# Last layernorm of a sandwich block: sums by accumulating outputs, squares on ScalarE, residual adds on VectorE

### What does this kernel compute?

```python
x = x + _layernorm(attn_block(_layernorm(x)))        # Mamba2-like scan beside an MLP
v = _layernorm(x)                                    # normed_x
sh = silu(v @ sw1.T) * (v @ sw2.T) @ sw3.T           # shared expert
y = sum over the 2 chosen experts of comb * (silu(v @ w1.T) * (v @ w2.T)) @ w3.T
x = x + _layernorm(y + sh)                           # the stage that the change touches
# _layernorm: (a - mean) / sqrt(var + 1e-5) over 256 columns; x is 4096 rows x 256, float32
```

### Which lines change?

The mean comes from a sum that VectorE's second product leaves in `sm5`, the variance from squares that ScalarE adds up in `sq5`. ScalarE squares all four tiles of a group and then norms the group before it. GpSimd computes the scales in eight small operations instead of four. The adds to `xa` go from GpSimd to VectorE, placed two groups later. `acc` has 12 buffers instead of 8, the scales three sets instead of two, `xa` loses four spare tiles, and a buffer of `yl` is free after the square instead of after the product.

```diff
-        xa = sb("xa", [P, NT + CH, DM])
+        xa = sb("xa", [P, NT, DM])
...
-                    sp.wait_ge(mixed, s + 1)
+                    sp.wait_ge(sq_done, s + 1)
                     load_late(s + YL)
...
-                    dve.scalar_tensor_tensor(acc[:, k, :], yl[:, k, DM:], cw[:, 1, t:t + 1], acc[:, k, :],
-                                             ALU.mult, ALU.add).then_inc(mixed, 1)
-                for s in pair:
-                    dve.wait_ge(mixed, s + 1)
-                    rc.mark(dve.bn_stats(st5[:, s % YL, :], acc[:, s % YL, :]))
-                rc.wait()
-                for s in pair:
-                    dve.bn_aggr(mv5[:, s % YL, :], st5[:, s % YL, :]).then_inc(mv_done, 1)
+                    dve.scalar_tensor_tensor(acc[:, q, :], yl[:, k, DM:], cw[:, 1, t:t + 1], acc[:, q, :],
+                                             ALU.mult, ALU.add, accum_out=sm5[:, q:q + 1]).then_inc(mixed, 1)
+
+            def last_adds(g):
+                for s in range(g * CH, (g + 1) * CH):
+                    t = late_tile(s)
+                    dve.wait_ge(nrm_ready, s + 1)
+                    dve.tensor_tensor(xa[:, t, :], xa[:, t, :], acc[:, s % AL, :], ALU.add).then_inc(out_ready, 1)
...
             mix(2)
             mix(3)
+            last_adds(0)
             mix(4)
             gate_sh(6, 1)
             gate_sh(6, 2)
             mix(5)
             gate_sh(7, 0)
+            last_adds(1)
             mix(6)
             mix(7)
             gate_sh(7, 1)
             gate_sh(7, 2)
-            for u in range(8, NT // 2):
-                mix(u)
+            for g in range(4, NT // CH):
+                last_adds(g - 2)
+                mix(2 * g)
+                mix(2 * g + 1)
+            last_adds(NT // CH - 2)
+            last_adds(NT // CH - 1)
...
+            def square(s):
+                act.wait_ge(mixed, s + 1)
+                act.activation(yl[:, s % YL, 0:DM], acc[:, s % AL, :], ACT.Square, accum_out=sq5[:, s % AL:s % AL + 1]).then_inc(sq_done, 1)

             silu_sh(5, 0)
             silu_sh(5, 1)
             silu_sh(6, 0)
-            norm_four(0)
+            square(0)
+            square(1)
+            square(2)
+            square(3)
             silu_sh(6, 1)
-            norm_four(1)
-            silu_sh(7, 0)
-            norm_four(2)
-            silu_sh(7, 1)
-            for g in range(3, NT // CH):
-                norm_four(g)
+            for g in range(1, NT // CH):
+                for u in range(CH):
+                    square(g * CH + u)
+                    if g == 1 and u == 1:
+                        norm_four(0)
+                if g == 2:
+                    silu_sh(7, 0)
+                    norm_four(1)
+                    silu_sh(7, 1)
+                elif g > 2:
+                    norm_four(g - 1)
+            norm_four(NT // CH - 1)
...
+                e5.mark(pool.tensor_scalar(mean, sm5[:, four], 1.0 / DM, 0.0, ALU.mult, ALU.add))
+                e5.link(pool.tensor_scalar(var, sq5[:, four], 1.0 / DM, 0.0, ALU.mult, ALU.add))
+                e5.link(pool.tensor_tensor(m2, mean, mean, ALU.mult))
+                e5.link(pool.tensor_tensor(var, var, m2, ALU.subtract))
+                e5.link(pool.tensor_scalar(var, var, 0.0, EPS, ALU.max, ALU.add))
+                e5.link(pool.tensor_tensor(r, var, nhalf[:], ALU.pow))
+                e5.link(pool.tensor_tensor(m2, mean, r, ALU.mult))
+                pool.tensor_scalar(nb, m2, -1.0, 0.0, ALU.mult, ALU.add).then_inc(sc5_ready, 1)
```

More of the change, by code:

```diff
@@ L31 @@
 SH = 2 * SI + NE
-XL, YL = 8, 8
+XL, YL, AL = 8, 8, 12
 KT1 = 16
@@ L247, in build @@
         sl = sb("sl", [P, YL, DM])
[L248 to L251, removed]
+        acc = sb("acc", [P, AL, DM])
+        sm5 = sb("sm5", [P, AL])
+        sq5 = sb("sq5", [P, AL])
+        r5 = sb("r5", [P, AL // CH, 6, 4])
         W = [bank(f"W{k}") for k in range(3)]
@@ L313, in build @@
         s_yl = [sem(f"s_yl{k}") for k in range(YL)]
-        mixed, mv_done, sc5_ready, nrm_ready, out_ready = (
-            sem("mixed"), sem("mv_done"), sem("sc5_ready"),
+        mixed, sq_done, sc5_ready, nrm_ready, out_ready = (
+            sem("mixed"), sem("sq_done"), sem("sc5_ready"),
             sem("nrm_ready"), sem("out_ready"))
@@ L1185, in mix @@
                 for s in pair:
-                    k, t, i = s % YL, late_tile(s), late(s)
+                    k, q, t, i = s % YL, s % AL, late_tile(s), late(s)
                     dve.wait_ge(s_yl[k], loads_landed(s))
-                    if s >= YL:
-                        dve.wait_ge(out_ready, s - YL + 1)
+                    if s >= AL:
+                        dve.wait_ge(out_ready, s - AL + 1)
                     if from_store(s):
-                        rc.mark(dve.scalar_tensor_tensor(acc[:, k, :], yl[:, k, 0:DM], cw[:, 0, t:t + 1], sl[:, k, :], ALU.mult, ALU.add))
+                        rc.mark(dve.scalar_tensor_tensor(acc[:, q, :], yl[:, k, 0:DM], cw[:, 0, t:t + 1], sl[:, k, :], ALU.mult, ALU.add))
                     else:
@@ L1194, in mix @@
                         dve.wait_ge(w3_done, 2 * (i // CH) + c // 2 + 1)
-                        ins = dve.scalar_tensor_tensor(acc[:, k, :], yl[:, k, 0:DM], cw[:, 0, t:t + 1],
+                        ins = dve.scalar_tensor_tensor(acc[:, q, :], yl[:, k, 0:DM], cw[:, 0, t:t + 1],
                                                        OUT[c // 2][:, (c % 2) * DM:(c % 2 + 1) * DM], ALU.mult, ALU.add)
@@ L1203, in mix @@
                 for s in pair:
-                    k, t = s % YL, late_tile(s)
-                    dve.scalar_tensor_tensor(acc[:, k, :], yl[:, k, DM:], cw[:, 1, t:t + 1], acc[:, k, :],
-                                             ALU.mult, ALU.add).then_inc(mixed, 1)
-                for s in pair:
-                    dve.wait_ge(mixed, s + 1)
-                    rc.mark(dve.bn_stats(st5[:, s % YL, :], acc[:, s % YL, :]))
-                rc.wait()
-                for s in pair:
-                    dve.bn_aggr(mv5[:, s % YL, :], st5[:, s % YL, :]).then_inc(mv_done, 1)
+                    k, q, t = s % YL, s % AL, late_tile(s)
+                    dve.scalar_tensor_tensor(acc[:, q, :], yl[:, k, DM:], cw[:, 1, t:t + 1], acc[:, q, :],
[5 more added lines that the diff above has]
+                    dve.tensor_tensor(xa[:, t, :], xa[:, t, :], acc[:, s % AL, :], ALU.add).then_inc(out_ready, 1)
             gate_sh(5, 0)
@@ L1402, in norm_four @@
                     s = g * CH + u
-                    act.activation(acc[:, s % YL, :], acc[:, s % YL, :], ACT.Identity, bias=r5[:, g % 2, 2, u:u + 1],
-                                   scale=r5[:, g % 2, 1, u:u + 1]).then_inc(nrm_ready, 1)
+                    act.activation(acc[:, s % AL, :], acc[:, s % AL, :], ACT.Identity, bias=r5[:, g % 3, 2, u:u + 1],
+                                   scale=r5[:, g % 3, 1, u:u + 1]).then_inc(nrm_ready, 1)
+            def square(s):
+                act.wait_ge(mixed, s + 1)
+                act.activation(yl[:, s % YL, 0:DM], acc[:, s % AL, :], ACT.Square, accum_out=sq5[:, s % AL:s % AL + 1]).then_inc(sq_done, 1)
             silu_sh(5, 0)
@@ L1542, in last_scales @@
             def last_scales(g):
[L1544 to L1558, removed]
+                four = slice(g * CH % AL, g * CH % AL + CH)
+                mean, var, m2, r, nb = (r5[:, g % 3, k, :] for k in (3, 0, 4, 1, 2))
+                pool.wait_ge(sq_done, CH * (g + 1))
+                if g >= 3:
+                    pool.wait_ge(nrm_ready, CH * (g - 2))
+                e5.mark(pool.tensor_scalar(mean, sm5[:, four], 1.0 / DM, 0.0, ALU.mult, ALU.add))
[6 more added lines that the diff above has]
+                pool.tensor_scalar(nb, m2, -1.0, 0.0, ALU.mult, ALU.add).then_inc(sc5_ready, 1)
             for g in range(NT // CH):
                 last_scales(g)
-                last_adds(g)
 def kernel(**inputs):
```

### Where does the old version spend its time?

The page is one execution under the profiler, slowest core; times in us unless marked ns, Lnnn a source line. Parts: engine busy times, 40 slices in busy tenths (PEclk is TensorE's granted clock), DMA queues, the critical chain, the costliest instruction groups (busy, mean ns, idle before and its releaser), DMA issues.

```text
span 989.0 us, 13786 instructions
## 1 busy us (share of the span) xinstructions
PE 910.7 (92%) x4568; PEld 691.1 (70%) x4569; DVE 629.9 (64%) x1335; ACT 365.7 (37%) x777; POOL 502.9 (51%) x639
## 2 busy tenths in 40 slices
PE   3899999999999999999999999699979999999960
PEld 2668768768768768768767767578857777777750
DVE  5577777777777777777776767679522332333695
ACT  2622622622622622632532532371123333333232
POOL 1257257257257257257257247301347777777366
PEclk9999999999999999999999999899999999999995
DMA  8200000000000000000000011151322223323684
GB/s 268 86 1 1 1 1 1 1 1 1 1 1 1 1 1 1 1 1 1 1 1 1 1 30 37 59 149 43 149 86 102 101 102 102 104 101 101 232 250 151
DMA packets 36789, 56.13 MB, mean 57 GB/s; under 512 B 4647, under 2 KB 27015, under 8 KB 36479
## 3 DMA queue, kind: packets, MB, share of 16 engines
q1 hardware_dynamic: 26843, 31.98, 10.1%
q0 software_dynamic: 7056, 19.28, 5.9%
q10 hardware_dynamic: 2836, 4.18, 1.2%
HBM read 34.98 MB, written 20.45 MB: 56 GB/s over the span
## 4 chain that ended last, share of the span: by engine, by line
PE 82%; DVE 11%; ACT 3%; DMA 1%; issue 1%; POOL 1%; SPq 0%; POOLq 0%; DVEq 0%
PE W L725 9%; PE W L452 8%; PE W L453 6%; PE W L454 6%; PE Y L567 6%; PE W L590 6%; PE O L590 5%; PE Y L778 3%; PE O L778 3%; PE I L547 3%; PE O L439 3%; PE W L439 3%; PE X L445 2%; PE X L532 2%; ACT ynT L1296 2%; DVE acc L1205 2%
## 5 line engine op out<-in xcount | busy, mean ns | idle before, releaser
L926 DVE TENSOR_TENSOR_SCAN mid<-X,ident 128x512 f32<-128x512 f32 x64 | 78.3, 1224 | 48.8 <-PE X L532 48.8
L725 PE MATMUL W<-w_s,he_sh 128*128 x300 | 101.4, 460 | 1.7 <-ACT he_sh L1382 1.7
L1524 POOL DMA_INDIRECT xl<-normed_x,gidx x75 | 73.8, 984 | 31.6 <-issue 20.4
L1538 POOL DMA_INDIRECT routed_y<-ob,sidx x72 | 71.3, 991 | 27.0 <-issue 19.2
L1163 DVE TENSOR_TENSOR he_sh<-he_sh,W 128x176 f32<-128x176 f32 x74 | 25.0, 338 | 87.9 <-ACT he_sh L1373 84.3
L452 PE MATMUL W<-split_h,split_w 128*128 128x512 f32 x176 | 77.2, 438 | 3.3 <-ACT split_h L1261 3.3
L1483 POOL TENSOR_TENSOR S<-S,dec 128x512 f32<-128x512 f32 x32 | 33.3, 1041 | 77.4 <-PE I L547 77.4
L725 PEld LDWEIGHTS W<-w_s,he_sh 128*128 128x128 f32 x300 | 56.6, 190 | 22.2 <-issue 2.4
L1303 ACT ACTIVATE ygn<-yg 128x512 f32<-128x512 f32 x32 | 20.2, 631 | 139.1 <-POOL yg L1493 139.1
L453 PE MATMUL W<-split_h,split_w 128*128 128x512 f32 x176 | 69.9, 397 | 0.0
L454 PE MATMUL W<-split_h,split_w 128*128 128x512 f32 x176 | 69.2, 393 | 0.0
(11 more groups left out here) (280 smaller groups left out, 2251.8 us busy)
## 6 DMA issues: line engine op xcount, KB each, us to landing
yl<-routed_y SPq DMA_DIRECT2D x32, 256.0 KB, 3.6
xa<-x SPq DMA_DIRECT2D x8, 512.0 KB, 3.6
out<-xa SPq DMA_DIRECT2D x32, 128.0 KB, 3.2
w_s<-w SPq DMA_DIRECT2D x1, 2816.0 KB, 9.7
shared_y<-yst SPq DMA_DIRECT2D x10, 256.0 KB, 2.1
sl<-shared_y SPq DMA_DIRECT2D x20, 128.0 KB, 3.8
normed_x<-v SPq DMA_DIRECT2D x4, 512.0 KB, 2.9
normed_x<-hs_sh SPq DMA_DIRECT2D x4, 512.0 KB, 2.8
```

Of the source, the lines that this page charges most:

```text
L725: mm = pe.matmul(bk[:, 0:w], xT[:, k, :], w12_s[:, k, cols], start=(k == 0), stop=(k == KD - 1))
L926: dve.tensor_tensor_scan(L[:, h, :], X[(h + 1) % 2][:, :], ident4[:, :, :].rearrange("p c t -> p (c t)"), 0.0, ALU.mult, ALU.add).then_inc ...
L1524: pool.indirect_dma_start(xl[:, n % XL, :], None, xn_dram, column(gidx, min(n, SJ - 1))).then_inc(s_g[n % XL], 16)
L1538: pool.indirect_dma_start(yr_dram, column(sidx, n), ob[:, n % 4, :], None).then_inc(s_sc[n % 4], 16)
```

### What were the times without the change?

| what | value |
|---|---|
| median of 3 runs | 993.34 us (991.17 to 994.22) |
| the profiled execution | 990.82 us, its span 989.0 us |
| busy over the span | PE 910.7, DVE 629.9, ACT 365.7, POOL 502.9 us |
| busy from 920 to 950 us (30 us) | PE 28.2, DVE 25.3, ACT 8.2, POOL 13.3 us |
| busy from 960 to 980 us (20 us) | PE 0, DVE 18.9, ACT 6.2, POOL 15.6 us |
| share of the DMA engines, 960 to 970 us | 0.99, 333 GB/s |

### What was predicted before the run?

VectorE was taken to bound the last 64 us; last product at 978.5 us against 978.4, tail 6.5 us against 6.4 and a little for accumulating outputs summed to plus 0.6 us: 994.0 us, range 990.3 to 997.8.

### What happened to the run time?

About level: a run takes 0.45% less time than it did.

The changed kernel takes 988.08 us (median of 8 runs, 984.95 to 990.23), the kernel before 993.41 us (median of 8, 989.50 to 994.22). The ratio is 0.9955 with a 95% interval of 0.9934 to 0.9975: faster by 2.5 to 6.6 us. The time of either kernel moves by some 5 us from run to run, and in the changed kernel's runs with the mean granted TensorE clock (a span of 983.1 us at 0.985, of 988.4 us at 0.978), so the stage is best read inside a trace, counted from the moment at which it begins. The two profiled executions have spans of 989.0 and 985.2 us. There is one trace of each kernel, here and in the experiments, so a figure read from a trace has no interval of its own.

What follows compares the result with a forecast made beforehand.

Steps and rivals of the forecast that it cites:

- The balance of a steady group: In the last 64 us, products of 3.45 us and 3.2 us to the last add: 6.7 us a group against 6.6.
- the relief of VectorE: VectorE, per group: 2 us less for statistics, another 0.8 us less without GpSimd's adds, against 1.7 us for four adds.
- new wait for ScalarE's squares and norm: After a group's last product VectorE waits about 0.6 us, then follows the norm: about 3.2 us from product to last add.
- The early groups: TensorE and ScalarE's order hold the pace; first adds begin near 937.4 us, where VectorE could start at 934.
- I expect the last product at 978.5, as before (978.4): VectorE's last product of the kernel was to come at 978.5 us, against 978.4 before the change.
- The tail: Behind the last product: a square, four more small GpSimd operations and cheaper adds, about 6.5 us against 6.4.
- The other side: Accumulation and ScalarE waits cost 0.25 us more a tile than assumed, and late loads add to it: 999 us.
- what the prediction had set aside for this: A little time for the accumulating outputs, unsized, within the forecast's sum of plus 0.6 us.

### Why was the prediction wrong: the last group and the drain behind it?

The forecast was 994.0 us (990.3 to 997.8), the measured time is 988.08 us, faster where no change was called likeliest. What the change did: of the 3.9 us by which the last stage is shorter in the traces (72.1 to 68.1 us), 2.0 lie ahead of the end of VectorE's last product and 2.0 behind the last add of the program, with 0.1 lost between. The stage is counted from VectorE's last copy of a routed slot, at 917 us, to the end. The other 1.4 us of the 5.3 by which the medians differ lie in no stretch of the two traces, and their cause stays open; the interval of the ratio, 2.5 to 6.6 us, holds 3.9.

**The balance of a steady group held.** The prediction set the relief of VectorE (statistics, GpSimd's adds) against a new wait for ScalarE's squares and norm, and came to 6.7 us for a group of four tiles against 6.6. Measured were 6.4 against 6.4: three groups took 19.2 us in either kernel. The wait is 1.07 us a group. With the adds put one pair of products later, so that the norm is done when VectorE comes to them, the group fell to 4.8 us and the kernel to 984.64 us, ratio to the kernel before 0.9918 against 0.9955. So the new wait did swallow the gain of the groups, as said: with the slower pace of the adds behind it, it is worth 1.6 us a group.

**The early groups held too.** The first adds were to start near 937.4 us, behind a silu and two squares on ScalarE; they started at 937.20 us. Part of that is luck: from the silu's start to the first add it took 1.9 us, but the silu stood at 935.28 us and not at the 935.90 us that the prediction took from the kernel before.

**The step that failed first: "I expect the last product at 978.5, as before (978.4)".** VectorE's last product ended at 976.5 us. The sum carried the balance of whole groups through the last one, but the wait and the adds of a cycle come behind its products, so in the last group they come behind the last product and not ahead of it. From its first product to its last the last group took 3.5 us, and before the change 5.7 us: 0.9 more for the statistics of its first pair of tiles and 1.3 more for products that ran beside GpSimd's adds (1.37 and 1.69 us instead of 0.84 and 0.88). Neither part of the change gives the kernel this gain alone. With the adds moved to VectorE and the statistics kept there, the last group's products took 4.4 us but began 1.6 us later, and the last product ended 61.7 us into the stage (61.5 before, 59.4 after). With the sums moved and all adds left on GpSimd, the last product ended at 55.4 us, but GpSimd fell behind, the last add ended at 73.0 us, and the kernel took 997.80 us against 992.89 before.

**The step that failed second, and as large: nothing was said of what follows the last add.** The tail was summed from the last product to the last add, 6.5 against 6.4 us, and that was right to 0.1 us (6.49 and 6.38). The prediction has no term for the stretch from the last add to the end, which leaves it as it was. It fell from 4.2 to 2.2 us. GpSimd's program closes with a DRAIN, which ended 4.0 us after its last operation. Before the change that operation was the very last add; now it is a scale that ends 2.6 us ahead of the last add's end, and the program ends 2.2 us behind that add, with the last store. The last four adds show it both ways: moved alone to VectorE in the kernel before, they gave 989.68 us, ratio 0.9978 (0.9960 to 0.9995), with 2.7 us less in the stage, 2.0 of it behind the last add; put back alone on GpSimd in the changed kernel, they took it to 991.64 us, ratio 0.9991 (0.9974 to 1.0007), with 3.2 us more.

**The main cause**, then: two thirds of the stage's gain come from four adds of 32, the last, leaving GpSimd (2.7 us of 3.9: 2.0 of the drain, 0.7 of faster adds). What the sums and the other adds bring on top is 1.2 us (from 69.4 to 68.1 us): against that kernel the last product ends 2.2 us earlier, and from there to the last add it takes 0.9 us longer (6.5 against 5.6 us), with a square and four more small GpSimd operations in it. This is also why the prediction's 6.5 against 6.4 us for that stretch came out: cheaper adds and a longer way to them cancel, as it had them.

**The other side**, accumulation dearer than assumed, didn't come: the reads of the accumulators take 82 ns on VectorE and 188 ns on ScalarE and overlap the next instruction. The instruction behind a pair of products starts 0.82 us after the pair with the reads (973.87 to 974.69 us) and 0.80 us without (973.56 to 974.36 us). Of the 5.9 us between the forecast and the measured time, 0.4 are what the prediction had set aside for this, 4.1 the two steps that failed, and 1.4 the part that stays open.

### What carries over to other kernels?

A balance per group says nothing of the last group: count what its last product has before it and what comes behind it, on their own. Read the engines' closing instructions as well as the last useful one, and let no engine with a long closing DRAIN, 4.0 us on GpSimd here, do the last piece of work. Where an engine waits a fixed time for another in each round, try the same work half a round later: here one moved line was worth 4.7 us in the stage, more than the 3.9 us of the whole change (by the medians, 3.4 us on top of 5.3).

### What did the runs show of the hardware?

- GpSimd's closing DRAIN ended 4.0 us after its last operation in each of the seven kernels, with an add last (984.8 to 988.8, 987.1 to 991.1, 991.8 to 995.8 us) and with a scale last (980.4 to 984.4 us in the changed kernel). In the changed kernel VectorE's took 0.46 us and ended within 0.1 us of its last add. How the 4 us come about no run here shows.
- GpSimd's adds and VectorE's products with both inputs in SBUF hold each other up: a pair of products takes 0.88 us alone and 1.69 us beside the adds, an add of GpSimd 0.72 us alone and 0.90 us (median of 32) in the kernel before. The Trainium skill, in SBUF — State Buffer, section "Who interferes with whom", says that a VectorE instruction with two inputs in SBUF contends with a GpSimd instruction that reads SBUF. The traces agree, and show the other side too: in the kernel before, GpSimd made four adds from 948.89 us on, in 3.19 us. Beside them a pair of products that takes one input from PSUM (`Y`) took 0.84 us, as a like pair at 959.86 us did without them, and the pair with two SBUF inputs right behind it took 1.63 us.

```profile
948.98 0.84 DVE L1195 SCALAR_TENSOR_TENSOR acc<-yl,cw,Y 128x256 f32<-128x256 f32 x2
949.86 1.63 DVE L1205 SCALAR_TENSOR_TENSOR acc<-yl,cw,acc 128x256 f32<-128x256 f32 x2
```

- Adds of 128x256 float32 on VectorE go at 0.33 to 0.34 us each, back to back, where a pair of products had suggested 0.42 us.
- A square of 128x256 with an accumulated sum takes ScalarE 411 ns and its read 188 ns, of which part overlaps: two squares follow each other after 0.41 us (976.13 to 976.54 us), and the norms, with scale and bias from SBUF and 587 ns each, go at 0.49 us.
